# One sign tile in seven and two lower halves in seven made by VectorE in the first attention layer, and dense products moved inside a chunk of the last layer

### What does this kernel compute?

```python
def _gat_layer(x, W, a_s, a_d, b, src, dst, n):
    h = x @ W
    logits = leaky_relu(h[src] @ a_s + h[dst] @ a_d, 0.2)
    m = segment_max(logits, dst, num_segments=n)
    e = exp(logits - m[dst])
    denom = segment_sum(e, dst, num_segments=n)
    coef = e / (denom[dst] + 1e-16)
    return segment_sum(coef[:, None] * h[src], dst, num_segments=n) + b
# x: (6250, 64) float32, 200000 edges (src, dst), edge_weight1: (200000, 1)
x = x + gcn(relu(layernorm(x)))                       # normalised sum over edges
h = relu(layernorm(x))                                # two attention layers, self loops added
x = x + gat(relu(gat(h, W1 64->32)), W2 32->64)
x = x + gat(relu(layernorm(x)), weight 64->64)        # rows normalised to length 1
h = relu(layernorm(x))                                # last layer: two message passes
h = relu(segment_sum(cat[h[dst], h[src], ew] @ W1 + b1, dst))        # 64 -> 128
x = x + log_softmax(relu(segment_sum(cat[h[dst], h[src], ew] @ W2 + b2, dst)))  # 128 -> 64
```

### What was edited?

In the first attention layer, tile 3 of each group of 7 gets its signs and its product with the counts from VectorE in one instruction (`scalar_tensor_tensor`, compare then multiply); ScalarE makes the other 6. For tiles 1 and 5 of a group, VectorE also makes "below", and TensorE multiplies "above" by the upper features alone (99 columns) and "below" by the lower ones (99), in place of 198 and 99. In the last layer's first pass `first_dense` moves from the end of a chunk's tiles to behind the group g = 4, and `second_dense` of the chunk before from the start of the next chunk to the end of this one, ahead of the wait for VectorE. The diff:

```diff
--- before.py
+++ after.py
@@ -71,6 +71,8 @@
 MIX_AT = 24
 OUT_AT = 32
 WHOLE = (0, 2)
+OWN_SIGN = 3
+WITH_BELOW = (1, 5)
 LINK_SLOT = (0, 1, 2, 0, 1, 2, 1)
 LN_EPS = 1e-5
 DEN_EPS = 1e-16
@@ -418,6 +420,7 @@
         next_s, tail = view(tail, [BLK, NB], fp32)
         under_s, tail = view(tail, [BLK, NB], fp32)
         steep_s, tail = view(tail, [BLK, NB], fp32)
+        against = under_s
         above, tail = view(tail, [BLK, NB], fp32)
         below, tail = view(tail, [BLK, NB], fp32)
         factors, tail = view(tail, [BLK, CHUNKS, 2, CB], fp32)
@@ -474,13 +477,29 @@
 
             return l == 1 and r % GRP in WHOLE
 
+        def own_sign(l, r):
+
+            return l == 0 and r % GRP == OWN_SIGN
+
+        def with_below(l, r):
+
+            return not whole(l, r) if l > 0 else r % GRP in WITH_BELOW
+
+        def sign_tiles(l, r=NB):
+
+            return sum(not own_sign(l, k) for k in range(r))
+
+        def signs_before(l):
+
+            return sum(CHUNKS * sign_tiles(k) for k in range(l))
+
         def below_tiles(l, r=NB):
 
-            return sum(not whole(l, k) for k in range(r))
+            return sum(with_below(l, k) for k in range(r))
 
         def below_before(l):
 
-            return CHUNKS * below_tiles(1) if l == 2 else 0
+            return sum(CHUNKS * below_tiles(k) for k in range(l))
 
         def groups_full(l):
 
@@ -1860,6 +1879,8 @@
                         weigh(s)
                     if s == STEPS - 1:
                         nc.vector.tensor_scalar(steep_s[:], scores[:, :, 0], STEEP, None, ALU.mult)
+                        if l == 0:
+                            nc.vector.tensor_scalar(against[:], scores[:, :, 0], -1.0, None, ALU.mult)
                         if l != 1:
                             nc.vector.tensor_reduce(top_p[:], scores[:, :, 0], AX.X, ALU.max)
                             dve.drain().then_inc(top_steps, 1)
@@ -1897,8 +1918,14 @@
                     g, j = divmod(r, GRP)
                     if j == 0:
                         dve.wait_ge(cnt_in[g], c * 32 + 32 * ((1 + l) * CHUNKS + 1))
-                    dve.wait_ge(signs_ready, c * NB + (n * ROWS + r + 1))
-                    nc.vector.tensor_tensor(above_at[r % RING], above_at[r % RING], counts_of(g, j), ALU.mult).then_inc(above_ready, 1)
+                    if own_sign(l, r):
+                        of = ROW2[:, bass.ds(c * CW, CW)] if not isinstance(c, int) else ROW2[:, c * CW:(c + 1) * CW]
+                        if not (isinstance(c, int) and c == 0 and r < RING):
+                            dve.wait_ge(tile_used, c * NB + (n * ROWS + r + 1 - RING))
+                        nc.vector.scalar_tensor_tensor(above_at[r % RING], of, against[:, r:r + 1], counts_of(g, j), ALU.is_gt, ALU.mult).then_inc(above_ready, 1)
+                    else:
+                        dve.wait_ge(signs_ready, c * sign_tiles(l) + (signs_before(l) + sign_tiles(l, r + 1)))
+                        nc.vector.tensor_tensor(above_at[r % RING], above_at[r % RING], counts_of(g, j), ALU.mult).then_inc(above_ready, 1)
 
                 def count_below(c, r):
 
@@ -1909,7 +1936,7 @@
                         dve.wait_ge(tile_used, c * NB + (n * ROWS + g * GRP + max(WHOLE) + 1))
                     dve.wait_ge(above_ready, c * NB + (n * ROWS + r + 1))
                     nc.vector.tensor_tensor(below_at[r % RING], counts_of(g, j), above_at[r % RING], ALU.subtract).then_inc(below_ready, 1)
-                    if j == GRP - 1:
+                    if l > 0 and j == GRP - 1:
                         dve.drain().then_inc(cnt_free, 1)
 
                 def fold_pieces(c):
@@ -1984,9 +2011,9 @@
 
                     for r in range(NB):
                         count_above(c, r)
-                        if l > 0 and r > 0:
+                        if r > 0 and (l > 0 or with_below(l, r - 1)):
                             count_below(c, r - 1)
-                        elif l > 0 and not first:
+                        elif r == 0 and l > 0 and not first:
                             count_below(c - 1, NB - 1)
                         if r == FOLD_AT and not first:
                             if isinstance(c, int) and c == 1:
@@ -2609,23 +2636,23 @@
                             of = above_at[r % RING]
                         elif whole(l, r):
                             of = counts_of(g, j)
-                        elif l > 0:
+                        elif with_below(l, r):
                             pe.wait_ge(below_ready, c * below_tiles(l) + (below_before(l) + below_tiles(l, r + 1)))
                             of = below_at[r % RING]
                         else:
                             if j == 0:
                                 pe.wait_ge(cnt_in[g], c * 32 + 32 * ((1 + l) * CHUNKS + 1))
                             of = counts_of(g, j)
-                        wide = moves[side].shape[2]
+                        wide = wide3 if l == 0 and with_below(l, r) else moves[side].shape[2]
                         for b in range(CB):
                             bank, at = places[side][b]
                             k = group_at(l, side, b)
                             if r == 0 and not first and k not in seen:
                                 pe.wait_ge(banks_kept, (c - 1) * len(groups) + (banks_before(l) + k + 1))
                             seen.add(k)
-                            last = nc.tensor.matmul(psum[:, bank, at:at + wide], of[:, b * BLK:(b + 1) * BLK], moves[side][:, r, :],
+                            last = nc.tensor.matmul(psum[:, bank, at:at + wide], of[:, b * BLK:(b + 1) * BLK], moves[side][:, r, 0:wide],
                                                     start=(r == 0 and at == 0), stop=(r == NB - 1), skip_group_check=True)
-                            if l == 0 and side == 1 and b == 0:
+                            if l == 0 and side == 1 and b == (CB - 1 if with_below(l, r) else 0):
                                 last.then_inc(tile_used, 1)
                             if l == 0 and side == 1 and b == CB - 1 and j == GRP - 1 and r < NB - 1:
                                 last.then_inc(cnt_free, 1)
@@ -2731,15 +2758,15 @@
                                             W4[:].rearrange("k t f -> k (t f)"), start=True, stop=True)
                 last.then_inc(second_done, 1)
 
-            def first_pass(c, second):
+            def first_pass(c):
 
                 for g in range(NGRP):
-                    if g == 0 and second:
-                        second_dense(c - 2)
                     pass_group(c, g, 4, H, 0, CHUNKS)
                     if g == 3:
                         turn_sums(c - 1)
-                first_dense(c - 1)
+                    if g == 4:
+                        first_dense(c - 1)
+                second_dense(c - 1)
                 pe.wait_ge(agg_kept, c + (2 * CHUNKS + 1))
 
             pe.sem_inc(second_kept, 1)
@@ -2748,10 +2775,8 @@
                 pass_group(0, g, 4, H, 0, CHUNKS)
             pe.wait_ge(agg_kept, 2 * CHUNKS + 1)
             pe.wait_ge(det_in, 16)
-            first_pass(1, False)
-            with pe.Fori(2, CHUNKS) as c:
-                first_pass(c, True)
-            second_dense(CHUNKS - 2)
+            with pe.Fori(1, CHUNKS) as c:
+                first_pass(c)
             for g in range(NGRP):
                 pe.wait_ge(pieces_ready, CHUNKS + g + 1)
                 pass_group(0, g, 5, Hn, 0, 2 * CHUNKS)
@@ -3293,7 +3318,8 @@
                             means_out(c - 1)
                         if r == EVICT_AT and not first:
                             keep_banks(c - 1)
-                        signs(c, r)
+                        if not own_sign(l, r):
+                            signs(c, r)
 
                 chunk(0, True)
                 chunk(1, False)
```

### Where does the old version spend its time?

One profiled execution on the slowest core, in us unless ns is written; L12 is line 12 of the kernel. 1 busy time (PEld: TensorE's weight loads), 2 busy tenths in 40 slices (PEclk: granted clock), 3 DMA queues, 4 the chain that ended last, 5 costly groups with the idle time before them and its releaser, 6 DMA issues. The chain is left out here.

```text
span 2942.4 us, 78516 instructions
## 1 busy us (share of the span) xinstructions
PE 2556.9 (87%) x26838; PEld 2191.4 (74%) x26839; DVE 2259.7 (77%) x5459; ACT 1597.1 (54%) x2016; POOL 349.6 (12%) x868
## 2 busy tenths in 40 slices
PE   3648999999999969999869899759999967999998
PEld 2645666566666649999868898649999967888997
DVE  8989999999999976666688998979999995222212
ACT  6024444444444439999788888668888840000101
POOL 0004434334434300000000000000000000000000
PEclk9878999999999979999989999979999978999999
DMA  3003443343344346676536556415455527888998
GB/s 103 0 1 84 126 117 83 101 129 94 83 117 126 107 139 198 220 252 219 185 111 220 184 179 207 134 61 182 170 191 200 177 88 248 291 298 301 320 359 307
DMA packets 448145, 493.85 MB, mean 168 GB/s; under 512 B 132101, under 2 KB 447465, under 8 KB 447850
## 3 DMA queue, kind: packets, MB, share of 16 engines
q1 hardware_dynamic: 300920, 409.16, 41.7%
q10 hardware_dynamic: 147060, 82.71, 9.6%
HBM read 402.61 MB, written 89.17 MB: 167 GB/s over the span
## 5 line engine op out<-in xcount | busy, mean ns | idle before, releaser
L2626 PE MATMUL psum<-sb_arena 128*128 128x198 bf16 (+2 forms) x14406 | 1093.4, 237 | 130.3 <-DVE sb_arena L1911 63.1
L2626 PEld LDWEIGHTS psum<-sb_arena 128*128 128x128 f16 x14406 | 1053.6, 99 | 159.9 <-DVE sb_arena L1911 74.4
L3250 ACT ACTIVATE sb_arena<-sb_arena 128x896 f16 (+1 forms) x1029 | 1009.2, 1050 | 139.7 <-PE psum L2626 87.6
L1901 DVE TENSOR_TENSOR sb_arena<-sb_arena 128x896 f16<-128x896 f16 x1029 | 629.4, 622 | 157.6 <-ACT sb_arena L3250 135.3
L1192 DVE TENSOR_SCALAR sb_arena<-sb_arena 128x392 f16<-128x392 f16 x2352 | 583.0, 315 | 0.0
L2912 ACT ACTIVATE sb_arena<-psum 128x784 f16<-128x784 f32 x392 | 323.3, 825 | 438.0 <-PE psum L2270 389.6
L2270 PE MATMUL psum<-sb_arena 128*128 128x392 f16 x2352 | 481.9, 343 | 39.2 <-ACT sb_arena L2874 20.7
L2698 PE MATMUL psum<-sb_arena 128*128 128x192 bf16 x4802 | 411.3, 246 | 27.4 <-DVEq L2036 15.7
L2698 PEld LDWEIGHTS psum<-sb_arena 128*128 128x128 f16 x4802 | 400.5, 98 | 37.2 <-DVEq L2036 16.6
L2270 PEld LDWEIGHTS psum<-sb_arena 128*128 128x128 bf16 x2352 | 290.1, 128 | 164.4 <-issue 61.8
L1911 DVE TENSOR_TENSOR sb_arena<-sb_arena 128x896 f16<-128x896 f16 x588 | 363.0, 618 | 2.3 <-PE psum L2640 0.9
(11 more groups left out here) (381 smaller groups left out, 1357.9 us busy)
## 6 DMA issues: line engine op xcount, KB each, us to landing
sb_arena<-counts SPq DMA_DIRECT2D x245, 896.0 KB, 6.5
sb_arena<-counts SPq DMA_DIRECT2D x245, 672.0 KB, 4.6
counts<-sb_arena ACTq DMA_DIRECT2D x56, 1344.0 KB, 5.6
sb_arena<-records SPq DMA_DIRECT2D x392, 6.0 KB, 1.7
sb_arena<-records ACTq DMA_DIRECT2D x392, 6.0 KB, 1.7
counts<-sb_arena SPq DMA_DIRECT2D x1, 5488.0 KB, 19.6
records<-sb_arena SPq DMA_DIRECT2D x1, 3124.0 KB, 8.9
counts<-sb_arena ACTq DMA_DIRECT2D x14, 112.0 KB, 1.8
```

Source lines behind the costliest of these rows:

```text
L1901: nc.vector.tensor_tensor(above_at[r % RING], above_at[r % RING], counts_of(g, j), ALU.mult).then_inc(above_ready, 1)
L2626: last = nc.tensor.matmul(psum[:, bank, at:at + wide], of[:, b * BLK:(b + 1) * BLK], moves[side][:, r, :], start=(r == 0 and at == 0), sto ...
L3250: nc.scalar.activation(above_at[r % RING], of, ACT.Sigmoid, bias=steep_s[:, r:r + 1], scale=STEEP).then_inc(signs_ready, 1)
```

### How fast was the old version?

| what | before |
|---|---|
| time, median of three runs | 2946.53 us (2941.65 to 2948.41) |
| the profiled execution, own time | 2944.26 us |
| its span | 2942.4 us |
| TensorE busy | 87% of the span |
| VectorE busy | 77% |
| ScalarE busy | 54% |
| a chunk of the first attention layer (1183 to 1379 us) | 57 tiles begun in 49 us windows, clock 1.00 |
| ... TensorE, VectorE, ScalarE busy in 49 us (1281 to 1330 us) | 46.59, 34.04, 49.00 us |
| ... in its beginning (1085 to 1134 us) | granted clock 0.83 |
| VectorE scalar_tensor_tensor, 128x448 fp32, elsewhere | 0.625 us |
| chunks of the last layer's first pass (2482.87 to 2673.5 us) | 39.61, 38.99, 36.88, 38.28, 36.87 us |

### What happened to the run time?

Faster: a run takes 0.65% less time than it did.

| what | before, same chips | after |
|---|---|---|
| time, median of nine runs each | 2948.41 us | 2928.72 us (2920.33 to 2935.6) |
| ratio after/before | | 0.9935, 95% interval 0.9918 to 0.9952 |
| the profiled execution, own time | 2944.26 us | 2927.98 us |
| its span | 2942.4 us | 2926.1 us |

The change makes the kernel faster by 0.65%, 19.7 us between the medians and 16.3 us between the two spans. It lies in the forecast range and 13 us above the forecast time.

A forecast was written before the change was run, and what follows sets the result against it. ScalarE was taken as the first attention layer's limit, TensorE close behind, all three engines nearly level after the change. From 2946.5 us, 26 us there and 4 us in the last layer gave 2916 us, 8 times in 10 between 2903 and 2934.

The forecast's parts named there:

- the 26 us forecast for the first attention layer: First attention layer: 4.4 us less in each of six chunks, little in the last, 26 us in all.
- ScalarE's sign tiles: First attention layer: ScalarE is the limit at 48.1 us a chunk; losing 7 of 49 sign tiles leaves 41.6 us.
- TensorE's time per tile: First attention layer: 14 tiles fall from 0.90 to about 0.67 us; chunk 41.0 us, 43 with the wait for copies.
- ScalarE's copies: First attention layer: ScalarE spends 2.4 us a chunk copying sums out; TensorE waits 2.2 us for the copies.
- VectorE's fold as an average: First attention layer: about 4.1 us of folding added to VectorE's tile operations gives 41 us a chunk, nearly level with the others.
- The prediction's path to slower: First attention layer: VectorE's in-order mix leaves TensorE gaps, clock 0.83, chunk 51.5 us, 24 us more, 2968 us; slower: chance 0.04.
- the 43.5 us that the prediction had as its best: First attention layer: lower end of the expected chunk time of 43.5 to 44 us after the change.
- The fused operation: First attention layer, VectorE: compare and multiply may take about 1.0 us, estimated from 0.625 us for a 448-column one.
- the forecast of 4 us: Last layer: 0.7 us a chunk saved, from the 1.0 us relu wait and perhaps some slow second_dense, less VectorE's uncovered reading.

### Why was the prediction right, and what its sum missed?

The forecast was 2916 us with a range of 2903 to 2934; the measured 2928.72 us is 19.7 us below the median of before, where 30 were expected. In short: the gain came from where the prediction looked for it, and a third of the 26 us forecast for the first attention layer was missing, because a block of VectorE's work that the prediction had averaged away stopped TensorE.

**The main cause of the gain.** Before the change, ScalarE's sign tiles set the time of a chunk (49 tiles) of the first attention layer, and the change gives 7 of the 49 to VectorE. The middle chunks went from 47.7 to 45.6 us. With the sign tiles moved but without the lower halves ("below" tiles, which VectorE makes for 2 tiles in 7 so that TensorE has fewer columns to multiply), the chunk is 46.2 us and the kernel at 0.9930 of before, as fast as the whole change within the intervals. With the lower halves but ScalarE making all signs, the chunk is 49.1 us, and a single run of the kernel took 2945.34 us beside a run of before of 2946.09 us. Both kernels also have the moved dense products, which by themselves came out at 0.9982. So the sign tile is the part that pays, as the prediction argued.

**TensorE's time per tile.** The prediction had 0.90 us for a plain tile and, as an estimate, 0.67 us for one with the lower half made by VectorE, 43 us a chunk with the wait for ScalarE's copies of the sums. When nothing else held it up, the changed kernel ran its chunk in 42.6 us, 679 of its matmuls without a gap in 40.55 us. That term was right. In the kernel before, 175 weight loads with their matmuls took 11.29 us, which is 0.903 us for the 14 of a tile, or 64.5 ns for one of 148 columns on average. The Trainium skill, "TensorE: Matmul & The Clock Gate", section "Back-to-back issue gap", gives N / 2.4 + 2.5 ns for an isolated matmul; worked out by that rule, seven of 198 and seven of 99 columns are, as an estimate, 0.90 us, and the trace agrees, although here they stand in a stream. The same section of the Trainium skill gives about 81 ns for a matmul of 128 columns with its weight load in a sustained stream; that doesn't fit the 64.5 ns of this kernel, and the measurement decides.

**The step that failed: VectorE's fold as an average.** The fold is the six operations by which VectorE adds up and scales the sums of the chunk before. The prediction added 4.1 us of folding to 37 us of tile work, saw 41 us against a chunk of 43.5 to 44, and took the fold as covered. It is one block of 4.0 us in an engine that works in order. Before the change VectorE had one operation of 0.535 us to start per tile of 0.93 us, caught up at once, and the block cost TensorE 0.5 us a chunk; in the changed kernel a group of seven tiles needs 6 x 0.535 + 1.07 + 2 x 0.535 = 5.35 us of VectorE in a pace of 5.8 us, and TensorE needs a lower half that stands right behind the block. TensorE stops for 2.1 to 2.4 us in every middle chunk, and in two of five the granted clock is 0.67 in the 3 us after it, which costs another 1.6 us in each. With the same six operations spread over six tiles the chunk fell from 45.6 to 42.6 us and the kernel to 2909.94 us, 0.9858 of before. The prediction's path to slower was gaps on TensorE followed by a lower clock, with the clock at 0.83 through the whole chunk and 24 us more in all. That was the right mechanism in a small dose: over the five middle chunks the gaps took 11.6 us and the lower clock 3.2 us.

**The terms by size.** The prediction took 4.4 us off each of six chunks and little off the last, 26 us. The first chunk, which has no fold, lost 6.3 us; the five middle ones 2.1 us each; the last 0.3 us. That is 17.1 us. With the fold spread, the whole layer's stretch took 307.9 us in place of 339.9, 32 us less: what the fold in one block costs, 14.9 us, is more than the 9 us that are missing against the forecast, because the chunk without it is shorter than the 43.5 us that the prediction had as its best.

**Two small slips in the sums.** ScalarE's copies were put at 2.4 us a chunk; their rows overlap and span 2.2 us, which gives 47.9 us for a chunk, where 47.7 were measured. And 24 us more than before is 2970 us, or 2966 us with the last layer's 4 us, not 2968.

**The fused operation.** VectorE's compare and multiply in one instruction was taken as about 1.0 us from a 448-column fp32 one. The next operation starts 1.07 us behind its start, and it is recorded with 1.15 us. Right within 7%.

**The last layer.** Here the change moves two sets of dense products of the first message pass, first_dense and second_dense, away from the end and the start of a chunk. Expected were 0.7 us a chunk, 4 us in all: the 1.0 us wait for the relu between them goes, part of the slow second_dense too, and VectorE's reading of the sums is no longer covered. The six waits of 1.0 us did go, but 0.81 us of waiting for VectorE came instead, so an undisturbed chunk went only from 36.87 to 36.71 us. The rest is the clock: before, four of the six second_dense products ran at about half of it and took 2.80 to 3.28 us in place of 1.83, with 0.7 us more behind one of them; in the profiled run of the change none did, nor did any stretch behind first_dense, and the six chunks lost 7.1 us, 1.0 of them by the order itself. That the forecast of 4 us was exceeded is luck of the profiled execution: in five of the seven profiled kernels that have the products moved, three of six chunks ran a stretch behind first_dense at half the clock, and the six took 226.7 us, a gain of 2.2 us. The moved products by themselves came out at 0.9982 of before, interval 0.9963 to 1.0002. What decides how often the clock falls there stays open.

**Elsewhere.** 3.7 us before the first attention layer and 2.3 us in the two attention layers behind it went the other way, in code that the change leaves alone. The start of the first attention layer moved between 1096.7 and 1109.0 us over the profiled kernels, so differences of a few microseconds between spans aren't the change's.

### What carries over to other kernels?

When an off-path, in-order engine is given more work, add up its load over the stretch, but also look for the longest block in its order and ask how long its consumer can live on what is buffered: here 4.0 us of folding in one piece cost 3 us a chunk, and with the same operations one per seven tiles TensorE's gaps were gone. Where VectorE had less to do per tile, without the lower halves, the same block cost nothing (46.2 us a chunk in one piece, 46.1 spread). Relieve the engine that sets the pace first; relief of the second one alone, TensorE, gave it longer gaps and a lower clock, and a chunk of 49.1 us in place of 47.7. Compare kernels stage by stage at fixed marks in the trace, since a part worth 2 us in one stage is smaller than the drift of the stages that it doesn't touch.

### What did the runs show of the hardware that was not expected?

- In the changed kernel an idle gap of 2.4 us on TensorE was followed by 3 us at a granted clock of 0.67 in two of five like chunks, and by 1.00 in the other three; with the lower halves alone, it was 0.50 to 0.63 behind a gap of 3.7 us in six of six chunks. In the kernel before, a gap of 3.2 us at the start of the second chunk was followed by 1.00. The lower of TensorE's two levels, 1.2 GHz, thus comes and goes between chunks of the same code.
- The clock also fell where TensorE was never idle by the records: behind the four fp32 products of first_dense, 3.8 us of which 1.2 us are weight loads. With the dense products alone the granted clock there was 0.53 over 3.3 us in one chunk and 1.00 in the next; 98 matmuls behind first_dense took 9.90 us in three of the six chunks and 8.26 in the others.
- VectorE's fused compare and multiply of 896 fp16 elements is recorded with 1146 ns, a plain product of the same size with 622 ns; the next operation starts 1.07 and 0.535 us behind their starts.
